# Moving the second subtraction of a three-term split, and the copy that follows it, later in the step of an attention and feed-forward kernel

## The edit

In the q steps TensorE's `q_less(uses[0], 1)` stands behind the fourth pair of scores and ahead of the down product, where it stood behind the third pair. ScalarE's `q_term(uses[0], 2)` stands behind the fourth exponential, where it stood behind the third. Between its old and its new place ScalarE has the placing of weights, the second layer norm's activation and the copy of `hT`, in the steps that have them. No instruction is added or removed.

```diff
@@ ScalarE
                 q_term(uses[0], 1)
                 exps(s, 2)
-                q_term(uses[0], 2)
                 if not in_q(uses):
                     attended(s)
                 n = chunk(s, 3)
...
                 exps(s, 3)
+                q_term(uses[0], 2)
                 if in_q(uses):
                     attended(s)
@@ TensorE
                 q_less(uses[0], 0)
                 exp_scores(s, 2)
                 max_scores(s, 2)
-                q_less(uses[0], 1)
                 if not in_q(uses):
                     values(s)
...
                 exp_scores(s, 3)
                 max_scores(s, 3)
+                q_less(uses[0], 1)
                 v = stage(s, LAG_DOWN)
```

## The program it belongs to

```python
def xattn(q, k, v):                      # 8 batches, 256 rows, 32 query heads, 8 kv heads, D = 16
    scores = jnp.einsum('bkgsd,bktd->bkgst', qh, kh) / scale
    weights = jax.nn.softmax(scores, axis=-1)
    return jnp.einsum('bkgst,bktd->bkgsd', weights, vh)

x = x + xattn(_layernorm(x), ctx_512, ctx_512)
h = _layernorm(x)
gate = _mx_linear(h, w_gate)             # both operands block-quantised, blocks of 32
up = _mx_linear(h, w_up)                 # 512 -> 2048
x = x + _mx_linear(jax.nn.silu(gate) * up, w_down)
```

## The kernel as it stood

| what | value |
|---|---|
| median of 3 runs | 602.98 us |
| profiled execution, its own time | 603.94 us |
| span of the profile | 601.8 us |
| PE (TensorE) busy | 471.8 us, 78% |
| DVE (VectorE) busy | 516.4 us, 86% |
| ACT (ScalarE) busy | 359.5 us, 60% |
| chain that ended last, by engine | PE 39%, DVE 21%, issue 13%, POOL 9%, ACT 8%, DMA 5% |
| copies of a term, L499 ACT | x72, mean 523 ns |
| subtractions, L861 PE | x48, median 376 ns |

### Profiler output for the unedited kernel

One profiled execution on the slowest core, in us unless ns is written; L12 is line 12 of the kernel. 1 busy time (PEld: TensorE's weight loads), 2 busy tenths in 40 slices (PEclk: granted clock), 3 DMA queues, 4 the chain that ended last, 5 costly groups with the idle time before them and its releaser, 6 DMA issues.

```text
span 601.8 us, 10466 instructions
## 1 busy us (share of the span) xinstructions
PE 471.8 (78%) x3344; PEld 238.5 (40%) x3344; DVE 516.4 (86%) x1016; ACT 359.5 (60%) x644; POOL 323.7 (54%) x365
## 2 busy tenths in 40 slices
PE   0426465477887789898998999899989999986874
PEld 0223233233433345454544545454544544442331
DVE  5997999998847599989989998999999886788684
ACT  7645443468758557766875676566565667652332
POOL 5784666555513065536545653654555375566564
PEclk9999999998869999999999999999999999999899
DMA  6396997523851915476184509236350000000000
GB/s 225 136 177 175 200 177 190 131 78 55 122 60 32 153 22 74 46 127 76 34 84 108 55 17 147 48 28 60 38 74 19 2 22 19 2 19 17 17 3 35
DMA packets 61877, 46.68 MB, mean 78 GB/s; under 512 B 3712, under 2 KB 52608, under 8 KB 61824
## 3 DMA queue, kind: packets, MB, share of 16 engines
q1 hardware_dynamic: 53264, 32.12, 35.4%
q10 hardware_dynamic: 8560, 13.90, 8.3%
HBM read 33.55 MB, written 12.06 MB: 76 GB/s over the span
## 4 chain that ended last, share of the span: by engine, by line
PE 39%; DVE 21%; issue 13%; POOL 9%; ACT 8%; DMA 5%; ACTq 2%; SPq 2%; POOLq 0%; DVEq 0%
PE abank L872 7%; DVE nm L631 7%; PE wabs L928 6%; PE gate_ps L886 6%; PE scores L804 5%; PE scores L822 5%; PE up_ps L895 5%; DMA kT<-q_scratch 3%; DVE wmax L607 3%; DVE ffn L685 3%; ACTq L522 2%; ACT pt L488 2%; DVE ffn L677 2%; POOL ffn L406 2%; ACT qTs L499 2%
## 5 line engine op out<-in xcount | busy, mean ns | idle before, releaser
L631 DVE TENSOR_REDUCE nm<-scores 128x2 f32<-128x512 f32 x256 | 172.8, 682 | 36.3 <-PE scores L804 35.3
L488 ACT ACTIVATE pt<-scores 128x512 f32<-128x512 f32 x256 | 150.5, 595 | 40.7 <-PE scores L822 35.6
L406 POOL TENSOR_TENSOR ffn<-ffn,u_inv 128x512 fp8e4<-128x512 f32 x64 | 67.1, 1049 | 136.4 <-DVE u_inv L617 136.4
L804 PE MATMUL scores<-kT,qT 96*128 96x256 bf16 x512 | 110.0, 304 | 30.4 <-ACT pt L488 22.7
L822 PE MATMUL scores<-qT,kT 99*128 99x512 bf16 x256 | 101.9, 398 | 2.8 <-DVE nm L631 2.3
L804 PEld LDWEIGHTS scores<-kT,qT 96*128 96x128 bf16 x512 | 50.3, 107 | 79.6 <-ACT pt L488 37.8
L447 POOL TENSOR_TENSOR ffn<-ffn,u_exp 128x512 bf16<-128x512 fp8e4 x64 | 67.0, 1048 | 25.3 <-DVE ffn L742 25.3
L415 POOL TENSOR_TENSOR ffn<-ffn,wscale 128x1024 bf16<-128x1024 bf16 x24 | 45.7, 1902 | 54.0 <-DVE ffn L691 54.0
L928 PE MATMUL wabs<-wT,ffn 128*128 128x512 bf16 x256 | 66.7, 383 | 10.0 <-ACT ffn L556 8.7
L872 PE MATMUL abank<-pt,va 128*32 128x256 f32 x1024 | 72.8, 404 | 1.4 <-ACT qTs L499 1.0
L895 PE MATMUL up_ps<-wT,ffn 128*128 128x512 bf16 x256 | 67.3, 386 | 5.3 <-DVE ffn L751 5.3
(11 more groups left out here) (80 smaller groups left out, 731.7 us busy)
## 6 DMA issues: line engine op xcount, KB each, us to landing
qT<-q_scratch SPq DMA_DIRECT2D x96, 128.0 KB, 6.0
q_scratch<-qTs SPq DMA_DIRECT2D x8, 960.0 KB, 9.4
xr<-in_x SPq DMA_DIRECT2D x8, 512.0 KB, 8.5
out<-xr SPq DMA_DIRECT2D x16, 256.0 KB, 2.1
xr<-in_L_ffn_w_gate ACTq DMA_DIRECT2D x6, 512.0 KB, 4.4
kT<-q_scratch SPq DMA_DIRECT2D x48, 64.0 KB, 6.6
xr<-in_L_ffn_w_up ACTq DMA_DIRECT2D x5, 512.0 KB, 8.1
xr<-in_L_ffn_w_down ACTq DMA_DIRECT2D x5, 512.0 KB, 5.6
```

Of the source, the lines that this page charges most:

```text
L406: gp.tensor_tensor(blocks(u8), blocks(u[v % 2]), spread(u_inv[:, :]), ALU.mult, saturate=False).then_inc(u8_done, 1)
L488: sc.activation(pt[g % 2][:, tc, hp * 512:hp * 512 + 512], s_bank["exp", 4 * g + n][:, :], ACT.Exp, scale=float(D) ** -0.5).then_inc(exp_d ...
L631: ve.tensor_reduce(nm[:, b % 2, c, h:h + 2], scores, AX.X, ALU.max, negate=True).then_inc(max_done, 1)
L804: last = te.matmul(s_bank["max", 4 * g + n][:, j * S:j * S + S], qT[b % 2][0:KROWS, G * kv + 2 * hp + j, c * P:c * P + P], kT[b % 3][0:KRO ...
```

## A guess before measuring

TensorE's fixed order was taken to set the pace from the first feed-forward block on. Batches 5 to 7 lose 2.0 us each (5.9), plus 0.5, less 1 for slack: 603.0 + 5.5, about 608.5 us, range 605.0 to 612.0.

## Timing with the edit

The edit cost 1.1% of the run time.

| | before | changed |
|---|---|---|
| median of 6 runs | 602.78 us (602.35 to 608.69) | 611.45 us (604.56 to 613.68) |
| ratio, 95% interval | | 1.0108 (1.0068 to 1.0148) |
| profiled execution, own time | 603.94 us | 610.38 us |
| span | 601.8 us | 608.4 us |

The ratio is taken without disturbed runs, so it isn't the ratio of the two medians. It makes about 6.5 us (0.0108 x 602.78), between 4.1 and 8.9 us. The forecast was 608.5 us, in a range of 605.0 to 612.0.

The account below looks back on a forecast made before the run.

Parts of the forecast that it names:

- The removed wait: TensorE, second subtraction: its 0.61 us wait for the second term's copy goes, but the fourth pair's second half still starts at 296.53.
- The subtraction's slot: TensorE, behind the fourth pair's second half: the subtraction now takes about 0.2 us more in each of nine steps, batches 5 to 7.
- The first step: First query-splitting step of batches 5 to 7: values' product waits for the third term's copy, starting near 299.3, 1.5 us lost.
- the second: Second query-splitting step of batches 5 to 7: the down product should hide the moved copy; 0.2 us lost.
- The third step: Third query-splitting step of batches 5 to 7: another ScalarE copy stands ahead of the moved copy; about 0.25 us lost.
- One microsecond off for slack: Whole kernel: 1 us taken off the summed loss for slack.
- Batches 3 and 4: No down product covers the copy: 1 to 2.5 us lost each on TensorE, most absorbed; 0.5 us added.
- the absorbing transfer: Batches 3 and 4: an 8.46 us transfer of keys ends the chain there, so most of their TensorE loss is absorbed.
- The way to the other side: Earlier fourth pair starts exponential and next batch's DMA issue 0.7 us sooner in eight batches: 599 us; chance of faster 0.05.

## Afterwards

### Why the prediction was right, and where its terms missed

**The cause.** The kernel became some 6.5 us slower, because the change delays the moment at which the attention bank, which the values' product and the query split share, comes free. 5.0 us of it lie in batches 5, 6 and 7, whose steps that split queries also have feed-forward work, and 4.5 of these in three steps. In the first of the three splitting steps of such a batch, the third term's copy on ScalarE now stands behind the second layer norm's activation, which waits for GpSimd, and behind the fourth exponential. TensorE's product with the values needs the bank that this copy reads out, and idled 1.25 us for it where it had not waited. That step became 1.43 to 1.51 us longer in each of the three batches, in two profiles. With the copy alone moved, the step lost the same 1.44 to 1.49 us and the kernel took 611.05 us against 603.23; with the subtraction alone moved it lost 0.20 us and the kernel took 605.67 us. With the whole change but the layer norm's activation moved behind the copy it lost 0.19 us, and the kernel took 606.14 us.

**The removed wait was worth nothing: right.** A step computes four pairs of score tiles; ScalarE exponentiates the first tile of a pair, VectorE takes maxima of the second. The forecast said that the 0.61 us for which the subtraction waited lay in a hole that the third exponential ends anyway, since the fourth pair's second score tile reuses that exponential's bank. In the changed kernel the first tile of the fourth pair did start early (295.36 with the trace's 0.33 us taken off, against 296.35; the 0.6 us that was forecast for it was too little, and as worthless), and the second then waited 0.79 us for the exponential and started when it always had. With the subtraction moved only in between these two tiles, the first and second steps stayed within 0.03 us and the kernel took 602.96 us against 603.37. The Trainium skill, page "PSUM — Partial Sum Buffer", section "Engine vs sequencer instructions", says that ScalarE's queue is strictly first in, first out and that matmuls start and complete in program order; for ScalarE the trace with the copy alone moved agrees: the copy stood ready for 2 us with its input done (302.23 to 304.22) behind an activation that waited 0.83 us for GpSimd.

**The subtraction's slot, 0.2 us: right.** Taken out of the hole, the subtraction costs the distance to the next start: 0.19 to 0.20 us in the first and second steps with the subtraction alone moved.

**The first step, 1.5 us: right** (1.43 to 1.51), and the second, 0.2 us: right (0.19 to 0.20).

**The third step, about 0.25 us: wrong.** It lost 0.00 to 0.01 us. The forecast let the copy of the transposed feed-forward input (`hT`) delay the moved copy, and left out that the transposes which feed it no longer stand behind the subtraction. Timeline, third step of batch 6, kernel before and then changed, which runs 2.03 us late here:

```profile
310.47 0.38 PE L916 MATMUL wabs<-ident,ffn 128*128 128x128 bf16 x4
...
310.91 0.38 PE L804 MATMUL scores<-kT,qT 96*128 96x256 bf16 x2
...
311.20 0.60 ACT L582 ACTIVATE ffn<-wabs 128x512 bf16<-128x512 bf16 x1 [0.16 <-issue]
```

```profile
312.10 0.38 PE L915 MATMUL wabs<-ident,ffn 128*128 128x128 bf16 x4 [0.23 <-ACT ffn L556]
...
312.59 0.62 ACT L581 ACTIVATE ffn<-wabs 128x512 bf16<-128x512 bf16 x1
...
312.77 0.39 PE L804 MATMUL scores<-kT,qT 96*128 96x256 bf16 x2
```

With the 2.03 us taken off, the transposes come 0.4 us earlier, the copy of them 0.64 us earlier, and the fourth pair's second tile 0.17 us earlier, which pays for the 0.11 us of a subtraction half as wide. Where the copy alone was moved, with the transposes still behind the subtraction, the third step did lose 0.31 us. So a batch lost 1.68 us and not 2.0, and the three batches 5.04 us and not 5.9.

**One microsecond off for slack: wrong.** There was none. Steps are marked by the start of the activation on the gate product; from step 48 to step 77, behind the last query split, the changed kernel took 173.50 and 173.79 us, the kernel before 173.54 and 173.49, so nothing of the shift was given back. These two misses, 0.9 us too much and 1.0 us too little, cancel: the forecast had 4.9 us left for batches 5 to 7, close to the 5.04 us measured, and that closeness is luck.

**Batches 3 and 4, 0.5 us: probably too small, not settled.** Here no down product stands ahead of the values' product, and the forecast said 1 to 2.5 us lost in each batch, most of it absorbed by the 8.46 us transfer of keys behind batch 4. In the changed kernel's first profile the product waited for the third copy in all six of their query-splitting steps, 0.72 to 1.16 us each; with the subtraction alone moved it did so too, 0.56 to 0.78 us each. Marks on the copy of the attention output show where that goes, as means over the three profiles with the third copy and the subtraction where they were or nearly (the kernel before twice, and the subtraction between the two tiles) and over the five with the change or a part of it. Batch 4's splitting steps (19 to 23) took 21.2 us and then 23.8, and the way from there to step 28 32.4 and then 30.4: 2.6 us lost, 2.0 of them given back, as forecast. Batch 3's (11 to 15) took 28.9 us and then 32.3, and steps 15 to 19 24.0 and then 23.1: 3.4 us lost, only 0.9 given back. Part of the 3.4 is TensorE's clock: in steps 11 to 15 the three had a mean granted clock of 0.82 to 0.88 (28.3 to 29.8 us), the five one of 0.69 to 0.89, and the lower it was, the longer they took (30.3 us at 0.89, 31.8 at 0.83, 32.7 at 0.74, 33.0 at 0.73, 33.5 at 0.69). At like clocks (28.6 us at 0.88 against 30.3 at 0.89, 29.8 at 0.84 against 31.8 at 0.83) some 2 us are left, an estimate.

Before step 11 the five were 1.0 us shorter. Up to step 28 that makes 236.6 and 238.7 us, 2.1 us more, with a scatter of 2 us and more in either group (235.39 to 238.28, and 236.11 to 242.00). So the absorbing transfer holds for batch 4 and says nothing of batch 3. That batch 3 carries the rest, and whether the added waits bring the low clock, was not tried by a run of its own.

**The total.** The forecast was 603.0 + 5.5 = 608.5 us, though its terms (5.9 + 0.5 - 1.0) add up to 5.4. The comparison gives +6.5 us (4.1 to 8.9) and, repeated, +7.2 us (4.5 to 10.0). 5.0 us of that are shown step by step; the rest, some 2 us, lies in the stretches that scatter, probably in batch 3. Every kernel with the copy or the subtraction behind the fourth pair has such a rest: by their ratios 2.5 us beyond the counted steps with the subtraction alone, 2.4 with the copy alone, 1.9 with the norm behind the copy. The range up to 612.0 held the median of 611.45 us, near its upper end. The way to the other side, an earlier fourth exponential and an earlier transfer of the next batch, did not come in batches 5 to 7: in the first step the fourth exponential started when it had before, since the layer norm's activation holds it, and not its scores.

### What to carry to other kernels

Before a wait is taken out of an engine's fixed order, look at what the instructions behind it wait for: here the gap of 0.61 us was also the gap of a bank's reader, and removing one cause left the other. Look also at what stands ahead of a copy that frees a shared bank: here an activation that waited for a third engine held it up, and moving that one activation out of its way took the loss of the step from 1.5 us to 0.2. And compare two kernels step by step on a mark that repeats: 20 steps agreed to 0.1 us where whole runs scattered by several.

### What the runs showed of the hardware

The end of the kernel, where the feed-forward part runs alone, isn't steady. From step 77 on (the tenth from last activation on the gate product) the same program took 56.21 us in one profile and 52.64 us in the next. Chain of waits of the changed kernel's first profile:

```profile
582.05 1.71 PE gate_ps L886 x4
...
587.20 0.86 PE gate_ps L886 x4
```

Four matmuls took 1.71 us and five microseconds later 0.86, a factor of two: the granted clock was 0.50 from 582 to 584 us and 1.00 from 587.2 to 588.9, that is 1.2 GHz and then 2.4. Ahead of the slow stretch TensorE had idled 1.27 us before the down product at 572.7 and 0.58 us before the gate product at 574.3, which then took 1.60 us where others take 1.03. In the second profile of the same program the granted clock from 575 to 601 us was 1.00, where the first had 0.81. The Trainium skill, page "TensorE: Matmul & The Clock Gate", section "What's actually happening", says that the clock's throttle has only two states; the durations here agree, 1.71 and 0.86 us for the same four matmuls. The profiles of the other kernels go the same way. With a mean granted clock of 0.96 in the 45 us from step 77 on, the stretch to the end took 52.64 and 53.01 us, with 0.92 53.32, with 0.89 54.73 and 54.83, with 0.85 54.75, 56.21 and 57.30. So up to 4 us between two single profiles can be where the low clock happens to fall.

ScalarE overlaps its instructions: two exponentials of 0.60 us took 1.09 us together, and a copy of 0.59 us behind one started 0.47 us after it (298.38 to 298.85).
